# Norm work of the second token attention split over slots, and another order of gates, spare products and row loads at the experts' head

### What does this kernel compute?

```python
# the block: x = x + ffn(layernorm(x)), and ffn is
y = x + attention(layer_norm(x, g1, b1))      # 16 heads of 32, per batch
h = layer_norm(y, g2, b2)
gates = h @ Wg                                # 8 experts
top2, at = top_k(gates, 2); p = softmax(top2)
out = y + sum_k p[k] * (relu(h @ W1[at[k]]) @ W2[at[k]])
```

### What does the change do?

In the second token attention the first statistics, the residual copy and the second statistics are taken for batches 0 to 3 ahead of the first slot. For batches 4 to 7 they come in a step "rest" at the end of slots 0, 1 and 2. In the experts' stage VectorE copies out gates 0 and 1 between the norm passes of the second half, and gate 2 right after them. TensorE's list has one ahead step between gate 2 and token 4, one between gate 7 and the ranks, and ten behind the ranks; before it had none, three and nine there. ScalarE's exponential of the gaps moves with it. The first two loads of routed rows are issued by SyncE as soon as the scatters have landed, and no longer by ScalarE behind its last ahead copy.

```diff
@@ token_attention, dve_slot @@
-            return out + [("scale", t - 1, 1, 1)] * (c and SETS == 2) + [("output", t - 2, 0)] * o
+            out += [("scale", t - 1, 1, 1)] * (c and SETS == 2) + [("output", t - 2, 0)] * o
+            return out + [("rest", t)] * (t < 3 and not twin)
@@ token_attention, VectorE @@
-                rows_of_x.take(nc, first, range(B), x_sb)
-                if not twin:
-                    for b in range(B):
+                if twin:
+                    rows_of_x.take(nc, first, range(B), x_sb)
+                else:
+                    rows_of_x.take(nc, first, range(B // 2), x_sb)
+                    for b in range(B // 2):
                         last = rows_of_x.apply(nc, source[:, b, :], b, x_sb)
                     first(last)
-                    rows_of_mid.take(nc, first, range(B), source)
+                    rows_of_mid.take(nc, first, range(B // 2), source)
...
+                    if what == "rest":
+                        some = range(B // 2, B)
+                        if b == 0:
+                            rows_of_x.gather(nc, link, some, x_sb)
+                        elif b == 1:
+                            rows_of_x.finish(nc, link, some)
+                            for n in some:
+                                last = rows_of_x.apply(nc, source[:, n, :], n, x_sb)
+                            link(last)
+                        else:
+                            rows_of_mid.take(nc, link, some, source)
+                        continue
@@ experts, the lists @@
-        pe_steps = spare[:4] + token_steps + [("gate", B - 1)] + spare[4:7] + [("rank", 0)] + spare[7:] + routed_steps
+        token_steps.append(("gate", B - 1))
+        turn = token_steps.index(("token", B // 2))
+        pe_steps = spare[:4] + token_steps[:turn] + spare[4:5] + token_steps[turn:] + spare[5:6] + [("rank", 0)] + spare[6:] + routed_steps
...
-        act_steps.insert(act_steps.index(spare[7]), ("gap",))
+        act_steps.insert(act_steps.index(spare[6]), ("gap",))
@@ experts, SyncE @@
+                    if n == len(chunks) - 1:
+                        sp.wait_ge(full_s, spare_ring.count(0, ("ahead", j, 0)))
+                        sp.wait_ge(routes.scattered, 16 * 2 * B)
+                        for t in range(2):
+                            sp.dma_start(rows[:, t], routes.rows[t * P:(t + 1) * P, :]).then_inc(landed[t], 16)
                     sp.wait_ge(out_s, spare_ring.landed(0, ("ahead", j, DC - 1)))
@@ experts, ScalarE @@
-                    if t == ("rows", 0):
-                        act.wait_ge(routes.scattered, 16 * 2 * B)
-                        load_rows(0)
-                        load_rows(1)
@@ experts, VectorE @@
+                def gate_out(n):
+                    t = ("gate", n)
+                    dve.wait_ge(full_d, ring.count(t))
+                    nc.vector.tensor_copy(gate[:, n, :], ring.bank(t)[:, 0:E]).then_inc(out_d, 1)
...
                     link(last)
+                    if half:
+                        gate_out(0)
                     for n in some:
                         last = nc.vector.tensor_tensor(tokens[:, n, :], tokens[:, n, :], gain[:], ALU.mult)
                     link(last)
+                    if half:
+                        gate_out(1)
                     for n in some:
                         nc.vector.tensor_tensor(tokens[:, n, :], tokens[:, n, :], offset[:], ALU.add).then_inc(normed_x, 1)
+                gate_out(2)
...
-                for n in range(B):
-                    t = ("gate", n)
-                    dve.wait_ge(full_d, ring.count(t))
-                    nc.vector.tensor_copy(gate[:, n, :], ring.bank(t)[:, 0:E]).then_inc(out_d, 1)
+                for n in range(3, B):
+                    gate_out(n)
```

### What does the profiler show before the change?

How to read it: one execution, slowest core, us unless ns; L and a number is a source line. 1 busy time by engine, 2 the same in 40 slices (tenths; PEclk the granted TensorE clock), 3 DMA queues, 4 the chain that set the end, 5 groups by cost and what they waited for, 6 DMA issues and landing times. The chain is left out here.

```text
span 3978.7 us, 73941 instructions
## 1 busy us (share of the span) xinstructions
PE 3857.8 (97%) x30766; PEld 2707.3 (68%) x30766; DVE 2124.7 (53%) x4348; ACT 1264.8 (32%) x3165; POOL 1010.6 (25%) x857
## 2 busy tenths in 40 slices
PE   8999999999999999999989999999999999999897
PEld 4777777777777777877656556666666656667775
DVE  5555555555555555445554414565565556555456
ACT  3222322322222222134423211333333333333344
POOL 2020202010111101012212021454555454552222
PEclk9999999999999999999989899999999999999999
DMA  4111212121121211120122373212212202201000
GB/s 149 62 60 60 64 64 64 64 64 64 54 75 46 70 56 64 43 91 22 43 90 81 114 259 125 62 29 59 65 22 65 65 20 67 59 8 48 19 1 22
DMA packets 159832, 254.81 MB, mean 64 GB/s; under 512 B 28112, under 2 KB 66640, under 8 KB 157712
## 3 DMA queue, kind: packets, MB, share of 16 engines
q1 hardware_dynamic: 121584, 187.63, 14.5%
q0 software_dynamic: 13104, 47.98, 3.5%
q10 hardware_dynamic: 24816, 14.49, 1.7%
HBM read 216.97 MB, written 33.10 MB: 63 GB/s over the span
## 5 line engine op out<-in xcount | busy, mean ns | idle before, releaser
L577 PE MATMUL swishmax_attended<-swishmax_weights_t,swishmax_context 128*128 128x128 f32 x4096 | 520.1, 275 | 3.4 <-DVE swishmax_values_t L505 3.4
L577 PEld LDWEIGHTS swishmax_attended<-swishmax_weights_t,swishmax_context 128*128 128x128 f32 x4096 | 487.9, 192 | 3.8 <-issue 3.8
L1526 POOL TENSOR_TENSOR context_partial<-context_partial,context_weights_t 128x512 f32<-128x512 f32 x300 | 379.5, 1265 | 433.3 <-ACT context_weights_t L1537 416.8
L1709 PE MATMUL context_bank<-ahead_stream,ahead_staged 128*128 128x512 f32 x1024 | 473.3, 605 | 1.8 <-PEq L1116 1.8
L591 PE MATMUL swishmax_bank<-ahead_stream,ahead_w 128*128 128x512 f32 x1024 | 464.1, 596 | 7.2 <-DMA ahead_stream<-in_context_t_dram 7.2
L1600 DVE TENSOR_TENSOR context_weights_t<-context_score,context_shift 128x512 f32<-128x512 f32 x512 | 317.5, 682 | 225.1 <-PE context_score L1671 207.2
L435 ACT ACTIVATE swishmax_xes<-swishmax_score,swishmax_neg_max 128x512 f32<-128x512 f32 x256 | 177.2, 694 | 808.0 <-DVE swishmax_neg_max L470 808.0
L1585 DVE TENSOR_REDUCE context_neg_max<-context_score 128x1 f32<-128x512 f32 x512 | 317.7, 682 | 146.2 <-PE context_score L1656 144.6
L577 PE MATMUL swishmax_attended<-swishmax_weights_t,swishmax_sides 128*128 128x128 f32 x3072 | 384.9, 275 | 0.0
L1709 PEld LDWEIGHTS context_bank<-ahead_stream,ahead_staged 128*128 128x128 f32 x1024 | 184.0, 189 | 280.3 <-issue 272.7
L1537 ACT ACTIVATE context_weights_t<-context_weights_t 128x512 f32<-128x512 f32 x512 | 304.5, 628 | 188.5 <-DVE context_weights_t L1600 188.5
(11 more groups left out here) (375 smaller groups left out, 5592.9 us busy)
## 6 DMA issues: line engine op xcount, KB each, us to landing
ahead_stream<-in_context_t_dram SPq DMA_DIRECT2D x78, 1024.0 KB, 5.8
swishmax_context<-in_context_dram POOLq DMA_DIRECT2D x32, 1024.0 KB, 5.9
swishmax_down<-_L_xattn_value_down_dram SPq DMA_DIRECT2D x64, 256.0 KB, 4.5
swishmax_up<-in_L_xattn_value_up_dram SPq DMA_DIRECT2D x32, 512.0 KB, 6.2
ahead_values<-ahead_staged SPq DMA_DIRECT2D x14, 1024.0 KB, 9.0
context_values<-ahead_values SPq DMA_DIRECT2D x56, 256.0 KB, 3.9
experts_w<-in_L_ffn_W_dram SPq DMA_DIRECT2D x16, 512.0 KB, 11.9
context_shift<-context_minima ACTq DMA_DIRECT2D x32, 256.0 KB, 4.3
```

The lines of the kernel that those rows point to most:

```text
L577: last = nc.tensor.matmul(product(i)[:, m, :], side(left, c, k, m), weights_t[:, n % 2, right, k, :], start=c == 0 and k == 0 and m == 0 a ...
L1526: link(nc.gpsimd.tensor_tensor(acc, acc, w_t[:, :, k, :], ALU.add))
L1709: last = nc.tensor.matmul(bank_t[:], w["k"][:, k, g * P:(g + 1) * P], context_t[:, c, k, :], start=k == 0, stop=k == DC - 1)
```

### How long did it take before?

| | |
|---|---|
| median of three runs | 3982.45 us (3980.03 to 3982.64) |
| the profiled execution's own time | 3980.66 us |
| its span in the profile | 3978.7 us |
| granted TensorE clock, mean | 0.985 |
| PE busy | 3857.8 us, 97% |
| DVE busy | 2124.7 us, 53% |
| ACT busy | 1264.8 us, 32% |
| POOL busy | 1010.6 us, 25% |

### What did the forecast say?

TensorE was taken to bound both places, with its idle time and half clock to be won. Attention 8 us plus experts' stage 16 us made 24, less 2 for contention: 22 us, 3960 us, range 3952 to 3970.

### Did it help?

Run time stayed within half a per cent, down by 0.36%.

| | before | after |
|---|---|---|
| median | 3981.61 us (3973.71 to 3985.48, 7 runs) | 3965.38 us (3962.40 to 3974.22, 7 runs) |
| ratio to before | | 0.9964, 95% interval 0.9955 to 0.9973 |
| the profiled execution's own time | 3980.66 us | 3963.18 us |
| its span | 3978.7 us | 3961.4 us |

A forecast was written before the change was run, and what follows sets the result against it.

The forecast's parts named there:

- the experts' part: Experts' head and routed rows: shorter TensorE waits and less half clock there, 16 us gained in sum.
- the attention's part: Second attention's head: less idle time and half clock of TensorE, less 1 us charged for slots 0 to 2; 8 us gained.
- Waits for tokens and gates: Experts' head: TensorE's waits of 1.1 us for a token and 2.90 us for a gate both go, 4 us.
- Half clock behind them: Experts' head, last tokens and gates: of about 9 us lost by half clock some 5 come back.
- Row loads by SyncE, with one more ahead step: Routed rows: loads about 4 us earlier and a 3.4 us ahead step take 6 us off the wait, 1 us off cold clock.
- 2 us charged for the scatters contending with the second weights: Experts' stage: second weights load later against the ranks and contend with the scatters, 2 us taken off the gain.
- Attention's head: Second attention, before the first hidden tile: 7.3 us leave the path, idle falls to about 2 us, 2 us of clock return.
- The norm work of batches 4 to 7: Second attention, slots 0 to 2: 2.7, 4.2 and 5 us of VectorE mostly fit gaps of about 4 us; 1 us charged.
- The way to the other side: Row loads land 10 us later behind second weights, slot 2's late rest stalls slot 3; eats 22 us, ends at 3984 us.

The follow-up runs named there:

- the experts' part alone: Changed kernel with the attention's part undone, all norms of eight batches before the first slot; 0.9969 of before (0.9957 to 0.9982).
- the row loads by ScalarE: Changed kernel with the first two loads of routed rows issued by ScalarE behind its last ahead copy; 3992.91 us (1 run), before 4006.16 us in that session.
- the late statistics moved: Changed kernel with slot 2's second statistics of batches 4 to 7 before the output's eviction instead of behind it; 0.9954 of before (0.9937 to 0.9972).
- these with the query's own wait: Kernel with slot 2's statistics moved before the output's eviction, and the first query waiting only for its own weights; 0.9958 of before (0.9941 to 0.9974).

### Why the prediction held its range and was wrong about the attention

The kernel became faster by 14.3 us (ratio 0.9964, interval 0.9955 to 0.9973), 3981.61 to 3965.38 us by medians. 3960 us was forecast, 22 us less, with a range of 3952 to 3970 that holds the time. The gain of 22 us itself lies above the interval of 10.8 to 17.9 us. The time fell into the range because the experts' part came near its forecast, partly by luck (in the profiled run its clock gave 3 us more than forecast and its row loads 4 us less), and because the range was wide enough to do without the attention's part, which gave nothing.

The main cause is that TensorE reached the ranks of the experts' stage earlier, 31.7 us into the stage instead of 47.2. Of these 15.5 us, 3.4 are an ahead step (a product for a later attention that TensorE can do at any time) that now stands behind the ranks, 4.0 are two waits that went (1.1 us for token 4 and 2.9 us for a gate's bank), and the remaining 8.1 us are products that ran at full clock where before the granted clock was 0.50 for some 20 us, from 2261 to 2281. With only the experts' part changed the kernel took 0.9969 of before (0.9957 to 0.9982). Each of the two edits there carries one wait: without the ahead step among the tokens TensorE waited 1.83 us for token 4, with the gates copied out late 1.73 us for a gate, and the ranks came at 41.7 and 38.6 us. Behind either wait the clock was half, but that the wait brought it is not shown: in five of six profiles with neither wait the clock also fell for a while.

- **Waits for tokens and gates, 4 us: right.** 1.1 and 2.9 us went.
- **Half clock behind them, 5 us: right in kind, mis-sized in the profile.** It gave 8 us there. Over six profiles that keep both edits (the changed kernel and five variants of it, the last with fewer weights loaded) the ranks came at 31.7, 36.8, 33.4, 36.7, 38.4 and 35.0 us, 35.3 on the mean; that leaves 4.5 us for the clock (47.2 - 35.3 - 3.4 - 4.0). The forecast of 5 us was near that mean, and the profiled run was the luckiest of them. Of the kernel before there is one profile, so that its own share of luck is not known.
- **Row loads by SyncE, with one more ahead step: 6 us off the wait and 1 us of clock forecast: the step that failed in the experts' part.** Half of the 6 us came, and none of the clock: behind the wait it was 0.50 in both kernels. The wait fell from 7.19 to 4.35 us, by 2.8 us. That is the ahead step of 3.4 us standing where TensorE had waited, less 0.6 us by which the rows came later against the ranks. The forecast let the loads go out 4 us earlier, 3.8 us behind the last scatter's issue, but the scatters had landed only 6.3 us behind it. The loads went out 1.5 us earlier against the ranks (33.2 us behind them, before 34.7), and SyncE stood waiting for the scatters until then. Nor did an earlier issue give the first rows anything: with ScalarE issuing them 5.2 us later they were reached 42.3 us behind the ranks, with SyncE 42.4, before 41.8. The rows land when the burst of second weights is through the DMA engines, which move about 410 GB/s there; with 3.5 MB of these weights left out they were there in time, 37.9 us behind the ranks, and no wait was left. Against ScalarE's issue the first tile's expert product came 0.9 us earlier, by the second load; against the kernel before, not at all (44.7 and 44.6 us behind the ranks).
- **2 us charged for the scatters contending with the second weights: too much.** The rows were reached 0.6 us later against the ranks, and with 3.5 MB of second weights left out the scatters had landed 0.6 us sooner.
- **Attention's head, 7.3 us off the norm chain and 2 us of clock: half right.** The wait for `hidden`, the normalised tile that the queries are made of, did fall, from 9.29 to 2.84 us. But the first queries wait for all four weights, and these had only just landed when the norms ended late; with the norms early TensorE waited 3.59 us for the last of them, where it had waited 0.83. The sum took one releaser away and did not ask which came next. The cold clock stayed (6.38 us for the queries, 6.53 before). 3.8 us were left. With the query waiting for its own weights alone the attention took 2.9 us less (220.98 against 223.85 us).
- **The norm work of batches 4 to 7, put into slots 0 to 2, said to fit gaps of about 4 us and charged with 1 us: the step that failed in the attention. It cost 4.9 us.** The work in slots 0 and 1 cost nothing, as the queries of slot 2 were still 3.8 us ahead. Slot 2's 5.4 us of VectorE stood behind the output's copy, where the gap was 0.40 us and not 4. Through the maxima, the exponentials and one copy on ScalarE they held up TensorE by 2.73 us, with half clock behind it. With the same step put before that copy, where VectorE had stood idle for 6.34 us before the change too, the attention took 223.9 us instead of 228.6.
- **The way to the other side**, that SyncE's row loads would stand behind the second weights and that slot 2's late step would stall slot 3, named both places that failed. It had them at 22 us; slot 3 took 4.9 us, and the loads lost no more than 0.6 us against the ranks.

So the attention's part, forecast at 8 us, gave -1.0 us (and -1.0 to -3.1 us over five profiles of the same code), and the experts' part, forecast at 16, gave 14.9 us in its profile (89.06 to 74.12 us to the rows) and nearer 11 us on the mean of the profiles (11.9 to the ranks, less about 0.6 behind them). What stays open: how much of the gain is the clock in a given run, since it differed between profiles of the same code; what makes the clock fall there with no wait ahead of it; and no experiment tried the attention's part alone.

### What carries over to other kernels?

Before a wait is priced, list everything that the waiting step needs and when each came: the gain ends where the second of them stands. Work moved off the head must go where its engine is idle in that slot, before the step that the next slot needs at once, and the way to look is over the engines that this one feeds, down to the bank that a copy frees. When a load could go out is told by the landing of what it waits for, not by its issue. And look at what else the DMA engines move then: here, with their share at 1.01 or more, loads issued 5.2 us earlier were reached no earlier. In such a place, move the bulk out of the way, or put useful products into the wait, as the ahead step here did.

### What did the runs show of the hardware?

TensorE's granted clock fell to about 0.50 with no wait of over 0.3 us ahead of it in four profiles that keep both edits of the experts' head: the experts' part alone, the row loads by ScalarE, the late statistics moved, and these with the query's own wait. It fell behind or within the first four tokens and three gates, short products of 128 and 8 columns in rotating PSUM banks, over which TensorE was busy for 4.51 of 4.80 us. The bridging ahead step then took 5.1 to 6.7 us instead of 3.7. In a fifth, with seven of the eight second weights left out, it fell only at the last gates, and the ahead step behind them took 6.07 us. In the changed kernel's own profile the clock stayed at 1.00 over the same instructions. The Trainium skill (TensorE: Matmul & The Clock Gate, A second HAM failure mode: psum-queue depth-cycling) tells of a kernel whose clock swung because TensorE stood idle briefly and often between groups of products. These traces agree in that the clock fell without a long wait; but they show a single idle time of 0.29 us there, so that brief idle times as the cause are not shown.

With the DMA engines full, the first row loads of 256 KB took 9.1 us to land in the changed kernel; over all its row loads the median was 3.2 us. With seven of the eight second weights left out the first ones took 2.6 us. A scatter's last issue stood 6.3 us ahead of the landing of all in the changed kernel, and 5.7 us with those weights left out.
